# A projection taken row by row and ahead of the last gate tile, and two interleaved ScalarE chains, at the head of a scan layer

## The edit

The last of the four gate tiles moves from the first list of tiles to the second, behind the tile of `dbc`. The tile of `dbc` no longer waits for all four groups of `u`: each of its four pairs waits for its own group. On ScalarE the last gate's `silu` comes after the four of `u`, in front of the exponential of `A_log`. The first three step-size tiles wait for `dbc` to be taken out, the fourth for the last gate as well. The absolute value of group t+1 is issued before the exponential of group t, and each exponential and logarithm waits for its own input only.

```diff
-            for t in range(NT):
-                tiles.append((feature_tile(w_in, sc.rt if i else XT, col(NT + t)), sc.z[:, t], {"silu": 1}, None))
-            L.first = Tiles(tiles, before)
-            tiles = [(feature_tile(wx, sc.u, slice(0, P)), sc.dbc, {}, None)]
+            gates = [(feature_tile(w_in, sc.rt if i else XT, col(NT + t)), sc.z[:, t], {"silu": 1}, None)
+                     for t in range(NT)]
+            L.first = Tiles(tiles + gates[:NT - 1], before)
+            tiles = [(feature_tile(wx, sc.u, slice(0, P)), sc.dbc, {}, None), gates[NT - 1]]
-            tiles += [([(wdt[:, col(t)], sc.dbc)], sc.c[:, t], {"col": w[n + "dtb"][:, t:t + 1]}, 0)
+            tiles += [([(wdt[:, col(t)], sc.dbc)], sc.c[:, t], {"col": w[n + "dtb"][:, t:t + 1]}, t // (NT - 1))
                       for t in range(NT)]
...
             tiles_tensor(L.first)
-            nc.tensor.wait_ge(u_ready, NT * (i + 1))
-            tiles_tensor(L.second)
+
+            tiles_there(nc.tensor, L.first, 4)
+            pairs, dst = L.second.tiles[0][0:2]
+            for c, (lhs, rhs) in enumerate(pairs):
+                nc.tensor.wait_ge(u_ready, NT * i + c + 1)
+                last = nc.tensor.matmul(bank(0), lhs, rhs, start=c == 0, stop=c == NT - 1)
+            last.then_inc(proj_ready, 1)
+            tiles_there(nc.tensor, L.first)
+            tiles_tensor(L.second, slice(1, None))
...
-                if t < NT - 1:
+                if t < NT - 2:
                     tiles_scalar(L.first, slice(NT + 1 + t, NT + 2 + t))
+            tiles_scalar(L.second, slice(1, 2))
...
+            def size(t):
+                tiles_there(nc.scalar, L.second, t + 2)
+                a.step(nc.scalar.activation(sc.soft[:, t], sc.c[:, t], ACT.Abs))
+                made[t] = a.count
+
+            def fall(t):
+                nc.scalar.wait_ge(act_step, made[t])
+                a.step(nc.scalar.activation(sc.soft[:, t], sc.soft[:, t], ACT.Exp, scale=-1.0))
+                made[t] = a.count
+
+            size(0)
             for t in range(NT):
-                tiles_there(nc.scalar, L.second, t + 1)
-                a.step(nc.scalar.activation(sc.soft[:, t], sc.c[:, t], ACT.Abs))
-                a.settle()
-                a.step(nc.scalar.activation(sc.soft[:, t], sc.soft[:, t], ACT.Exp, scale=-1.0))
+                if t + 1 < NT:
+                    size(t + 1)
+                fall(t)
             for t in range(NT):
-                a.settle()
+                nc.scalar.wait_ge(act_step, made[t])
                 nc.scalar.activation(sc.soft[:, t], sc.soft[:, t], ACT.Ln, bias=1.0).then_inc(soft_log, 1)
```

More of the change, by code:

```diff
@@ L597, in tiles_tensor @@
         def tiles_tensor(t, part=slice(None)):
-            if t.before:
+            if t.before and part.start is None:
                 tiles_there(nc.tensor, t.before)
@@ L1405, in scan_scalar @@
             a.step(nc.scalar.activation(sc.aneg, sc.ae, ACT.Copy, scale=-1.0))
+            made = [0] * NT
+            def size(t):
[7 more added lines that the diff above has]
+            size(0)
             for t in range(NT):
-                tiles_there(nc.scalar, L.second, t + 1)
-                a.step(nc.scalar.activation(sc.soft[:, t], sc.c[:, t], ACT.Abs))
-                a.settle()
-                a.step(nc.scalar.activation(sc.soft[:, t], sc.soft[:, t], ACT.Exp, scale=-1.0))
+                if t + 1 < NT:
+                    size(t + 1)
+                fall(t)
             for t in range(NT):
-                a.settle()
+                nc.scalar.wait_ge(act_step, made[t])
                 nc.scalar.activation(sc.soft[:, t], sc.soft[:, t], ACT.Ln, bias=1.0).then_inc(soft_log, 1)
```

## What the kernel has to compute

```python
def _mamba_block(xn, p):
    in_w, cw, cb, xp_w, dtw, dtb, A_log, Dp, out_w = p
    xz = jnp.einsum('bld,ed->ble', xn, in_w)
    xi, z = jnp.split(xz, 2, axis=-1)
    xc = _depthwise_causal_conv(jnp.swapaxes(xi, 1, 2), cw, cb)
    u = jax.nn.silu(jnp.swapaxes(xc, 1, 2))
    dbc = jnp.einsum('ble,re->blr', u, xp_w)
    d_r, Bm, Cm = jnp.split(dbc, [R, R + N], axis=-1)
    delta = jax.nn.softplus(jnp.einsum('blr,er->ble', d_r, dtw) + dtb)
    A = -jnp.exp(A_log)
    deltaA = jnp.exp(delta[..., None] * A)
    deltaBx = delta[..., None] * Bm[:, :, None, :] * u[..., None]
    y = _selective_scan(deltaA, deltaBx, Cm)
    y = y + Dp * u
    y = y * jax.nn.silu(z)
    return jnp.einsum('ble,de->bld', y, out_w)
```

## Baseline

| | |
|---|---|
| median of 3 runs | 8125.95 us |
| profiled execution, its own time / its span | 8117.39 us / 8115.6 us |
| mean granted TensorE clock (1 is full speed) | 0.929 |
| busy share of the span: TensorE matmul, VectorE, ScalarE, GpSimd | 85%, 60%, 51%, 19% |
| absolute values (L1409) in the whole span | 64, that is 4 in each of 16 heads |
| idle time of ScalarE before them, ended by VectorE's L622 | 75.2 us in 16 waits |
| ScalarE's four `silu` of `u` (L1399) in the first head start at | 2534.55, 2535.55, 2537.12, 2538.84 us |
| last convolution (L1478) of that head ends at | 2537.23 us |
| ScalarE's exponential of `A_log` and its negation there | 2540.77 to 2541.32 us |

### Its profile

The page is one execution under the profiler, slowest core; times in us unless marked ns, Lnnn a source line. Parts: engine busy times, 40 slices in busy tenths (PEclk is TensorE's granted clock), DMA queues, the critical chain, the costliest instruction groups (busy, mean ns, idle before and its releaser), DMA issues.

```text
span 8115.6 us, 107667 instructions
## 1 busy us (share of the span) xinstructions
PE 6919.9 (85%) x37536; PEld 4127.1 (51%) x37536; DVE 4897.3 (60%) x11072; ACT 4105.4 (51%) x9454; POOL 1508.9 (19%) x884
## 2 busy tenths in 40 slices
PE   7888888888887888888888888889888997888888
PEld 4544554554554545455554555545555554554555
DVE  5555565565566777877777787754555444444455
ACT  4444444453455576766667676543344333333444
POOL 0000000000003433535334363400000000000000
PEclk9999999999998899899989999889999998989999
DMA  1000000000001010101001010010000005445554
GB/s 60 4 4 6 4 4 6 3 4 6 3 4 56 26 31 25 38 27 32 26 26 33 27 39 27 27 51 6 9 6 6 9 6 141 112 125 136 139 138 119
DMA packets 214067, 314.27 MB, mean 39 GB/s; under 512 B 10112, under 2 KB 143360, under 8 KB 211712
## 3 DMA queue, kind: packets, MB, share of 16 engines
q1 hardware_dynamic: 213520, 307.19, 13.7%
HBM read 205.17 MB, written 102.50 MB: 38 GB/s over the span
## 4 chain that ended last, share of the span: by engine, by line
PE 69%; DVE 15%; ACT 9%; issue 5%; DMA 1%; DVEq 0%; SPq 0%; another core or an unknown queue 0%; ACTq 0%
PE psum L608 13%; PE psum L1381 11%; PE psum L1045 7%; PE psum L775 6%; PE psum L1367 5%; PE psum L784 5%; PE psum L816 4%; PE psum L1058 4%; PE psum L1883 4%; ACT arena L912 3%; DVE arena L867 3%; PE psum L762 2%; ACT arena L899 2%; PE psum L797 2%; PE psum L1786 1%
## 5 line engine op out<-in xcount | busy, mean ns | idle before, releaser
L912 ACT ACTIVATE arena<-arena 128x512 f32<-128x512 f32 (+3 forms) x2304 | 1390.2, 607 | 162.6 <-DVE arena L864 93.2
L1465 POOL TENSOR_TENSOR arena<-arena 128x1024 f32<-128x1024 f32 x512 | 1228.0, 2401 | 1093.7 <-DVE arena L1521 1088.7
L1521 DVE TENSOR_TENSOR_SCAN arena<-arena,psum 128x512 f32<-128x512 f32 x960 | 1161.4, 1218 | 83.0 <-PE psum L1367 22.4
L784 PE MATMUL psum<-const,arena 128*128 128x128 f32 x6912 | 1035.4, 289 | 103.3 <-ACT arena L899 74.7
L784 PEld LDWEIGHTS psum<-const,arena 128*128 128x128 f32 x6912 | 776.0, 146 | 566.0 <-ACT arena L912 307.4
L1381 PE MATMUL psum<-arena,const 128*128 128x512 f32 x2048 | 1048.3, 604 | 0.0
L1367 PEld LDWEIGHTS psum<-const,arena 128*128 128x128 f32 x3840 | 506.0, 148 | 601.0 <-issue 545.4
L775 PE MATMUL psum<-arena 32*128 32x512 f32 (+6 forms) x4608 | 637.2, 555 | 177.1 <-DVE arena L867 106.5
L867 DVE CUSTOM_DVE_ANT_0 arena<-psum,edge 128x512 f32<-128x512 f32 (+3 forms) x1280 | 602.3, 527 | 229.8 <-PE psum L775 229.3
L608 PE MATMUL psum<-arena 128*128 128x512 f32 (+6 forms) x1552 | 651.7, 567 | 89.9 <-SPq L342 34.8
L1367 PE MATMUL psum<-const,arena 128*128 128x128 f32 x3840 | 604.3, 285 | 109.5 <-ACT arena L1438 109.5
(11 more groups left out here) (195 smaller groups left out, 8804.1 us busy)
## 6 DMA issues: line engine op xcount, KB each, us to landing
arena<-bc_mid SPq DMA_DIRECT2D x272, 256.0 KB, 3.3
rel_mid<-arena SPq DMA_DIRECT2D x32, 1026.0 KB, 12.9
arena<-rel_mid SPq DMA_DIRECT2D x32, 1024.0 KB, 5.7
rel_mid<-arena SPq DMA_DIRECT2D x32, 770.0 KB, 8.9
arena<-rel_mid SPq DMA_DIRECT2D x32, 768.0 KB, 4.3
rel_mid<-arena SPq DMA_DIRECT2D x32, 514.0 KB, 8.4
arena<-rel_mid SPq DMA_DIRECT2D x32, 512.0 KB, 4.1
x_sb<-x_mid SPq DMA_DIRECT2D x27, 512.0 KB, 3.9
```

What stands on the lines that cost most here:

```text
L784: last = nc.tensor.transpose(ring_bank(s)[:, kb * P:(kb + 1) * P], at.t[:, (n - 1) % 2, e, kb * P:(kb + 1) * P], ident)
L912: nc.scalar.activation(strip, strip, ACT.Exp, scale=1.0 if at.mode == "decay" else -1.0, bias=at.nmx[:, 4 * (n % 2) + e:4 * (n % 2) + e + ...
L1465: nc.gpsimd.tensor_tensor(sc.hc[:, k % 4], sc.hs[:, k % 3], sc.c_all[:, k // 2 % 4].rearrange("p (o s) -> p o s", o=1).to_broadcast([P, NH ...
L1521: nc.vector.tensor_tensor_scan(sc.hs[:, k % 3, e], sc.da[:, q % 6], addend, 0.0, ALU.mult, ALU.add).then_inc(scan_done, 1)
```

## On the chip

The kernel needs nearly the same time, 0.33% less.

The changed kernel takes 8101.11 us (7 runs, 8099.82 to 8106.89) where the kernel before took 8126.69 us beside it (7 runs). The ratio is 0.9967, 95% interval [0.9957, 0.9976]: 25.6 us less, 1.6 us in each of the 16 heads. The profiled execution took 8102.57 us, its span 8100.8 us, with a mean granted clock of 0.926 (0.929 before).

What follows compares the result with a forecast made beforehand. The prediction took each head's chain, overlapped by nothing, to bound the kernel: 16 heads of 2.3 us are 37 us, and 8125.95 less 37 is 8089 us. Range 8074 to 8108 us in eight cases of ten.

Steps and rivals of the forecast that it cites:

- the head is a chain and that the scan waits behind it: In each head, nothing overlaps the chain from gates to logarithms; what it loses, the kernel loses, 16 times.
- TensorE's part: On TensorE in the head: dbc ready at about 2540.1 instead of 2543.2, step-size tiles 2.3 us earlier.
- ScalarE's part: On ScalarE behind the last gate: table load in the open, first absolute value at about 2544.2, not 2546.02, 1.8 us gained.
- Interleaving worth 0.5 us a head: ScalarE's absolute values and exponentials: independent pairs start 0.53 us apart, dependent ones 0.66; four times 0.13 saved, 0.5 us.
- 2.3 us a head: End of the head's chain: the logarithms' table load comes at about 2548.55 instead of 2550.87, 2.3 us earlier.
- All behind it moves along unchanged: Behind the logarithms' table load: everything shifts with it, so 16 heads of 2.3 us give 37 us.
- The way to a slower kernel that was named: TensorE's lower clock in the dbc tile: 3.4 us more against 2.3 gained, 1.1 lost per head, 8144 us; slower 0.03.

## Review

### Why the kernel became 25 us faster, and what of the prediction held

The main cause: the head of each scan layer is a chain with nothing beside it, and the change makes it 2.46 us shorter (24.54 to 22.08 us from the first tile's take-out to the logarithms' table load), 39 us in 16 heads. 1.90 us of this come from the tiles (with them alone a head takes 22.64 us): `dbc` is computed ahead of the last gate tile, its copy hides under that tile, and TensorE's waits of 1.21 and 0.85 us are gone. The other 0.56 us come from the interleaving on ScalarE. 25.6 us of them arrive (8126.69 to 8101.11 us, ratio 0.9967 [0.9957, 0.9976]). About a third is taken by TensorE's clock, which in the shorter batches is still near half speed at the first tiles, where it had been full or had risen sooner. With TensorE kept at work ahead of the heads by extra matmuls, in the kernel before and in the changed one alike, the distance between the two is 36.8 us (8107.34 and 8070.51 us) instead of 25.4.

The forecast was 8089 us, in 8074 to 8108. The measured 8101.11 lies inside, but the gain is two thirds of the forecast one, and nothing in the forecast worked out what was lost: that the loss stayed within the range is luck in part. Point by point:

- That the head is a chain and that the scan waits behind it: right. From the logarithms' table load to the first scan it takes 8.18 us in both kernels, in each head.
- TensorE's part, dbc 3.1 us and the step-size tiles 2.3 us earlier: right. The copy of dbc starts at 2539.76 where it had started at 2543.32; with the 0.38 us by which this execution came sooner taken off, 3.2 us. The step-size tiles start at 2541.21 instead of 2544.07, 2.5 us earlier by the same reckoning.
- ScalarE's part, the first absolute value 1.8 us earlier because the table load comes into the open behind the last gate: right, 1.87 us. In the changed kernel that load stands at 2542.02, directly behind the gate's take-out at 2541.41, where the one before was hidden in a wait of 4.70 us.
- Interleaving worth 0.5 us a head: right for the whole change (4.85 to 4.27 us, 0.58), because ScalarE comes to its inputs late enough that all are there. Alone it shortens the head by 0.23 us only, since ScalarE then waits for VectorE's take-outs, and the kernel with it alone took 8124.35 us beside 8117.52 us for the kernel before: no gain.
- 2.3 us a head: 2.45 measured.
- "All behind it moves along unchanged", which turned 2.3 us a head into 37 us: this step failed. What lies behind a head is the next head, and TensorE runs its first tiles at a clock that does not move along. Six of 16 heads gave 1.2 us less than they should (7.4 us with the small rest), and one of them reads a granted clock of 0.94 over its length where a full gainer reads 1.00; the first tile of a batch came 4.9 us later in sum; the scans and the rest of the batches added 3.7: 39 less 16 is the 23 us that block 1 gained in the profiled execution. The other blocks, which are not touched, differ there by 9 us the other way, three batches of block 3 taking about 3 us more each; the repeated run of the changed kernel has no such group, so nothing is built on it.
- The way to a slower kernel that was named, a lower clock in the dbc tile: it did not occur. The tile's 8 records took 3.60 us in each of the 16 heads, full speed. The lower clock sits earlier, in the first tiles of the head.

That the length of the heads brings this about, and not the moved tiles, is shown by kernels in which the two come apart. The kernel before with 1.17 us of idle copies added to each head, 19 us in all, became 28.4 us slower (8145.89 beside 8117.52), with the same late clock. The changed kernel with its heads stretched to 24.34 us took 8124.68 us, and the kernel before with its heads shrunk to 24.31 us by the interleaving took 8124.35 us: different order of tiles, same length, same time. With the extra matmuls ahead of it, the changed kernel kept the full 2.46 us in 13 of 16 heads, moved tiles and all. That the interleaving isn't at fault either is seen from the tiles alone: without it they gained 16.8 us of a possible 30.

The Trainium skill, "TensorE: Matmul & The Clock Gate", section "Part 1: The HAM clock gate (the 'warmup' mystery)", says that the window in which TensorE's activity is watched runs freely, and that one and the same kernel shows a different number of matmuls at the lower clock from run to run. This case's traces agree: in two executions of the changed kernel, as it is, the second batch's first take-out came after 3.64 us in one and 2.61 us in the other, and the head of the first batch's second layer took 22.08 us and 23.31 us.

What is argued only: why the kernel before was so well placed, with the first tile at full clock in six of eight batches and 348.1 to 348.3 us from batch to batch. A batch that begins in the lower clock takes longer and so shifts the next one; one that begins well keeps its distance. That would draw the batches to a few distances, and the values seen (348.1 before, 344.8 to 347.4 after; with the kernel before delayed 351.5 to 351.7 in four batches, 353.7 and 353.9 in two) fit it in part, but no run tested it by itself. Nor did a run test what the clock does to the scans: there it is read from the traces only.

### What to carry to other kernels

- A chain that shortens by d in each of n repetitions gave n times d here only where the clock moved along (39.1 us in the heads with the extra matmuls in both kernels, 31.8 without them). Where TensorE starts each repetition out of an idle stretch, look at the granted clock of the first tiles before and after. If it differs, the chain's gain and the clock's loss are two numbers; tell them apart by keeping TensorE at work ahead of both kernels, and compare those two.
- A small change in such a loop can't be judged by its total alone: 0.23 us less per head measured as no gain, 1.17 us more per head as 1.8 us more per head. Read the stretch itself in the trace.
- Interleaving dependent pairs on one engine pays in full only if the engine, and not the producer of its inputs, is late. With the inputs there in time, the interleaving took 0.56 us off a head instead of 0.23.

### What the runs showed of the hardware

- Matmuls of zeros whose result nobody reads kept the clock at full speed for the tiles behind them: 4 matmuls (8 records, 3.60 us, so at full speed themselves) in a wait of 4.39 us, directly behind other matmuls, and the way from a first layer's result to the next layer's first take-out fell from 12.1 to 9.56 us in all eight batches of the kernel before with these matmuls added. In the changed kernel with them it did so in six of eight; two took 11.2 and 10.9 us.
- ScalarE's switch of table costs its 1.28 us and 0.03 us around it here: the gate's take-out ends at 2542.01, the load runs from 2542.02 to 2543.30, and the next exponential starts at 2543.32. The Trainium skill, "ScalarE: Activation LUTs", section "What ACT_TABLE_LOAD costs", has 1283 ns for the load, which the trace repeats, and a drain on top that makes about 2.66 us; the 1.31 us from operation to operation in this trace decide here.
